# Two rows for a running maximum, and short attentions with diagonal blocks, split stores and one buffer per job

### What is the reference?

```python
# wide attention (stage 4), N = 256 queries, 1 + 1601 keys, HEADS = 16, DH = 64
q = split_heads(x @ Wq) * DH ** -0.5
k, v = split_heads(context @ Wkv), with the null key and value ahead
sim = jnp.einsum('bhid,bhjd->bhij', q, k)
out = softmax(sim) @ v, then @ Wout and a layer norm

# differential attention (stage 6), H = 16, DH = 8, S = 256
s0 = jnp.einsum('bhqd,bhkd->bhqk', q0, k0) * scale - bias + causal
s1 = jnp.einsum('bhqd,bhkd->bhqk', q1, k1) * scale - bias + causal
diff_weights = softmax(s0) - lamb * softmax(s1)
heads = jnp.einsum('bhqk,bhkd->bhqd', diff_weights, v)

# causal attention (stage 9), H = 16, D = 8, S = 256
attn = jnp.einsum('bhqd,bhkd->bhqk', q, k) / jnp.sqrt(jnp.float32(D))
attn = softmax(jnp.where(causal, attn, MASK_VALUE))
out = jnp.einsum('bhqk,bhkd->bhqd', attn, v)
```

### What was edited?

Four things are changed.

1. Wide attention: `top` gets two rows, used by units in turn. The first copy of a unit now waits for the turn of the unit before the last.
2. Short attentions, blocks: with two query and two key blocks of 128, `look_a` and `score_a` now make the two diagonal blocks of four heads (eight passes of 128 columns over two banks, with a mask pass in each bank) and `look_b` and `score_b` the block of late queries and early keys, which needs no mask. VectorE keeps the off-diagonal maxima in `off` and takes the minimum of the negated pair before the split.
3. Values: the probabilities of both blocks that see the early keys are read as one strided operand of 256 columns, so that 12 passes a round (24 records) become 8 (16 records).
4. Stores and buffers: SyncE stores only the high parts of chunk 0, then loads the queries. GpSimd stores the mid and low parts of chunk 0, loads the keys of the first sequence, and stores all of chunk 1. Each job has its own part buffer, so ScalarE no longer waits for stores. The mask constants are read into the space of `prob`.

```diff
         v = st.sb("v", [P, 2, len(tiles), 2 * P])
-        top = st.sb("top", [P, 2 * S])
...
+                            ins = pe.transpose(ps[:, bank, j * P:(j + 1) * P], top[:, key[1] % 2, j * P:(j + 1) * P],
+                                               ident[:, :])
                         ins.then_inc(ring_ready, 1)
...
+                        most = top[0:rows, u % 2, :].rearrange("p (e q) -> p e q", e=2)
                         if t == 0:
-                            if u:
-                                dve.wait_ge(ring_ready, plan.index["turn", u - 1] + 1)
+                            if u >= 2:
+                                dve.wait_ge(ring_ready, plan.index["turn", u - 2] + 1)
                             ins = dve.tensor_copy(most, got)
                         else:
...
+        self.pool_fixed(pool, 0)
+        self.store_chunk(pool, 0, (1, 2), self.stored)
+        self.load_side(pool, 0, 1, s["keys_loaded"])
+        for r in range(1, self.ring):
+            self.pool_fixed(pool, r)
+        self.store_chunk(pool, 1, (0, 1, 2), self.stored)
...
+    def store_chunk(self, eng, c, parts, done):
+        s = self.sem
+        cols = slice(c * 2 * BANK, (c + 1) * 2 * BANK)
+        for i, (chunk, r, side) in enumerate(self.jobs):
+            if chunk != c:
+                continue
+            for n in parts:
+                eng.wait_ge(s[("high_ready", "mid_ready", "low_ready")[n]], i + 1)
+                terms = [k for k, pair in enumerate(ORDER) if pair[side] == n]
+                step = terms[1] - terms[0] if len(terms) > 1 else 1
+                for e in range(2):
+                    dst = self.stack[r][side][e, terms[0]:terms[-1] + 1:step, :, cols].rearrange("r x t -> x r t")
+                    src = self.part[64 * e:64 * (e + 1), i, n, None, :].to_broadcast([64, len(terms), 2 * BANK])
+                    eng.dma_start(dst, src).then_inc(done[i], 16)
+
+    def wait_stored(self, eng, b):
+
+        for i, job in enumerate(self.jobs):
+            if job[0] == b // 4:
+                if b == 0:
+                    eng.wait_ge(self.stored_sp[i], 32)
+                    eng.wait_ge(self.stored[i], 64)
+                else:
+                    eng.wait_ge(self.stored[i], 96)
+
+    def load_side(self, eng, b, side, done):
+        if b % 4 == 0:
+            self.wait_stored(eng, b)
+        tile = (self.qst, self.kst)[side]
+        for x in range(self.sets):
...
-    def sp_store(self, sp, i):
-        s = self.sem
-        c, r, side = self.jobs[i]
-        cols = slice(c * 2 * BANK, (c + 1) * 2 * BANK)
-        for n, ready in enumerate(("high_ready", "mid_ready", "low_ready")):
-            sp.wait_ge(s[ready], i + 1)
-            terms = [k for k, pair in enumerate(ORDER) if pair[side] == n]
-            step = terms[1] - terms[0] if len(terms) > 1 else 1
-            for e in range(2):
-                dst = self.stack[r][side][e, terms[0]:terms[-1] + 1:step, :, cols].rearrange("r x t -> x r t")
-                src = self.part[64 * e:64 * (e + 1), i % 4, n, None, :].to_broadcast([64, len(terms), 2 * BANK])
-                sp.dma_start(dst, src).then_inc(self.stored[i % 4], 16)
-
-    def sp_chunk(self, sp, c):
-        mine = [i for i, job in enumerate(self.jobs) if job[0] == c]
-        for i in mine:
-            self.sp_store(sp, i)
-        for i in mine:
-            sp.wait_ge(self.stored[i % 4], 16 * 6 * (i // 4 + 1))
+                src = self.stack[x][side][e, :, :, b * S:(b + 1) * S].rearrange("r (d s) t -> (r d) s t", s=8)
+                eng.dma_start(self.slots_of(tile[64 * e:64 * e + len(ORDER) * HDS, b % self.ring, :, :], x),
+                              src).then_inc(done, 16)
...
     def run_sp(self, sp):
-        self.sp_chunk(sp, 0)
-        self.sp_load(sp, 0)
+        self.store_chunk(sp, 0, (0,), self.stored_sp)
+        self.load_side(sp, 0, 0, self.sem["stacks_loaded"])
         self.sp_load(sp, 1)
-        self.sp_chunk(sp, 1)
         for p in range(self.pairs):
             self.sp_rows(sp, p)
...
         if m % (2 * self.per_batch) == 0:
-            pe.wait_ge(s["stacks_loaded"], (b + 1) * self.loads * 16)
+            pe.wait_ge(s["stacks_loaded"], self.loads * 16 * (b + 1) - self.loads * 8)
+            if b == 0:
+                pe.wait_ge(s["keys_loaded"], self.loads * 8)
             if b < self.ring:
                 pe.wait_ge(self.fixed_loaded[b], self.fixed * 16)
         if m:
             pe.wait_ge(s["free_a"], m)
         for e in range(2):
-            pe.matmul(self.ps[:, e, :], self.eye[:, 0:P], self.later_last, start=True, stop=False)
-        for k in range(2):
+            pe.matmul(self.ps[:, e, :], self.eye[:, 0:P], self.later, start=True, stop=False)
+        for k, j in ((0, 0), (0, 1), (1, 0), (1, 1)):
             for e in range(2):
                 r0, r1 = 64 * e, 64 * e + self.rows
-                ins = pe.matmul(self.ps[:, e, k * S:(k + 1) * S], self.qst[r0:r1, ring, slot + k, P:S],
-                                self.kst[r0:r1, ring, slot + k, :], start=False, stop=k == 1)
+                own = slice(j * P, (j + 1) * P)
+                ins = pe.matmul(self.ps[:, e, (2 * k + j) * P:(2 * k + j + 1) * P], self.qst[r0:r1, ring, slot + k, own],
+                                self.kst[r0:r1, ring, slot + k, own], start=False, stop=k + j == 2)
         ins.then_inc(s["looked_a"], 1)
...
                 pe.wait_ge(s["free_b"], m)
-            pe.matmul(self.ps[:, 2, :], self.eye[:, 0:P], self.later[:, :], start=True, stop=False)
         else:
             pe.wait_ge(s["half_look"], m + 1)
         r0, r1 = 64 * e, 64 * e + self.rows
         for k in range(2):
-            ins = pe.matmul(self.ps[:, 2, (2 * e + k) * P:(2 * e + k + 1) * P], self.qst[r0:r1, ring, slot + k, 0:P],
-                            self.kst[r0:r1, ring, slot + k, 0:P], start=False, stop=e + k == 2)
+            ins = pe.matmul(self.ps[:, 2, (2 * e + k) * P:(2 * e + k + 1) * P], self.qst[r0:r1, ring, slot + k, P:S],
+                            self.kst[r0:r1, ring, slot + k, 0:P], start=True, stop=True)
         ins.then_inc(s["looked_b" if e else "half_look"], 1)
 
     def pe_score_a(self, pe, n):
@@ -3547,12 +3568,14 @@
         if n:
             pe.wait_ge(s["exp_a"], n)
         for e in range(2):
-            pe.matmul(self.ps[:, 3 + e, :], self.later[:, 0:P], self.eye_first, start=True, stop=False)
-        for k in range(2):
+            pe.matmul(self.ps[:, 3 + e, :], self.later[:, 0:P], self.eye, start=True, stop=False)
+        for k, j in ((0, 0), (0, 1), (1, 0), (1, 1)):
             for e in range(2):
                 r0, r1 = 64 * e, 64 * e + self.rows + PARTS
-                ins = pe.matmul(self.ps[:, 3 + e, k * S:(k + 1) * S], self.kst[r0:r1, ring, slot + k, 0:P],
-                                self.qst[r0:r1, ring, slot + k, :], start=False, stop=k == 1)
+                own = slice(j * P, (j + 1) * P)
+                ins = pe.matmul(self.ps[:, 3 + e, (2 * k + j) * P:(2 * k + j + 1) * P],
+                                self.kst[r0:r1, ring, slot + k, own], self.qst[r0:r1, ring, slot + k, own],
+                                start=False, stop=k + j == 2)
         ins.then_inc(s["scored_a"], 1)
 
     def pe_score_b(self, pe, n, e):
@@ -3561,14 +3584,17 @@
         if e == 0:
             if n:
                 pe.wait_ge(s["exp_b"], n)
-            pe.matmul(self.ps[:, 5, :], self.later[:, 0:P], self.eye[:, :], start=True, stop=False)
         else:
             pe.wait_ge(s["half_score"], n + 1)
         r0, r1 = 64 * e, 64 * e + self.rows + PARTS
         for k in range(2):
-            ins = pe.matmul(self.ps[:, 5, (2 * e + k) * P:(2 * e + k + 1) * P], self.kst[r0:r1, ring, slot + k, P:S],
-                            self.qst[r0:r1, ring, slot + k, P:S], start=False, stop=e + k == 2)
+            ins = pe.matmul(self.ps[:, 5, (2 * e + k) * P:(2 * e + k + 1) * P], self.kst[r0:r1, ring, slot + k, 0:P],
+                            self.qst[r0:r1, ring, slot + k, P:S], start=True, stop=True)
         ins.then_inc(s["scored_b" if e else "half_score"], 1)
+
+    def prob_of(self, n, col, cols):
+
+        return self.prob[:, n % 3 * 3 * BANK + col:n % 3 * 3 * BANK + col + cols]
 
     def pe_values(self, pe, n):
         s = self.sem
...
+        for kt in range(2):
             for k in range(4):
                 e, x = k % 2, k // 2
-                col = e * BANK + x * S + qt * P if kt == 0 else 2 * BANK + (2 * e + x) * P
-                ins = pe.matmul(self.ps[32 * k:32 * k + HDS + 1, 6, i * S + qt * P:i * S + (qt + 1) * P],
-                                self.vh[:, 2 * b + kt, first + k, :], self.prob[:, n % 3, col:col + P],
-                                start=(kt == 0), stop=(kt == qt))
+                off, own = (2 * e + x) * P, BANK + e * BANK + x * S
+                if kt == 0:
+                    step = own - off
```

(77 more changed lines are left out.)

19 lines of the change are left out of this document (7 added, 12 removed).

### What does the profiler show before the change?

How to read it: one execution, slowest core, us unless ns; L and a number is a source line. 1 busy time by engine, 2 the same in 40 slices (tenths; PEclk the granted TensorE clock), 3 DMA queues, 4 the chain that set the end, 5 groups by cost and what they waited for, 6 DMA issues and landing times. The chain is left out here.

```text
span 5407.0 us, 77657 instructions
## 1 busy us (share of the span) xinstructions
PE 4232.4 (78%) x29425; PEld 2213.8 (41%) x29507; DVE 3490.8 (65%) x5371; ACT 2440.3 (45%) x3320; POOL 1297.6 (24%) x963
## 2 busy tenths in 40 slices
PE   5630695999999999999994995894996586888872
PEld 3530234555555555555552332342443342222221
DVE  5469443676666667676665444566774456888867
ACT  2110241665565656565562222442564244777651
POOL 0000300455555555555553600000000000000000
PEclk5575797999999999999996997996997597999986
DMA  0010001000000000000001305314550315223200
GB/s 12 1 56 0 0 0 54 1 13 1 13 1 13 13 1 13 1 13 1 1 1 50 123 0 125 60 27 68 79 85 16 78 31 91 52 45 52 45 6 8
DMA packets 141075, 168.77 MB, mean 31 GB/s; under 512 B 19498, under 2 KB 110396, under 8 KB 139892
## 3 DMA queue, kind: packets, MB, share of 16 engines
q1 hardware_dynamic: 137812, 162.78, 14.4%
q0 software_dynamic: 1728, 1.08, 0.2%
q10 hardware_dynamic: 1184, 0.12, 0.0%
HBM read 126.36 MB, written 34.55 MB: 30 GB/s over the span
## 5 line engine op out<-in xcount | busy, mean ns | idle before, releaser
L2785 POOL TENSOR_TENSOR arena<-arena 128x512 f32<-128x512 f32 (+1 forms) x768 | 1094.9, 1426 | 889.1 <-ACT arena L2741 849.8
L2251 ACT ACTIVATE arena<-ps 128x1024 f32<-128x1024 f32 (+1 forms) x688 | 703.3, 1023 | 324.9 <-PE ps L2176 314.3
L2832 DVE TENSOR_TENSOR arena<-arena 128x1024 f32<-128x1024 f32 (+1 forms) x448 | 655.2, 1463 | 81.3 <-ACT arena L2768 81.3
L2269 DVE TENSOR_REDUCE arena<-ps 128x2 f32<-128x826 f32 (+1 forms) x576 | 564.6, 980 | 172.6 <-PE ps L2122 164.4
L2734 ACT ACTIVATE arena<-ps 128x1024 f32<-128x1024 f32 (+1 forms) x448 | 432.2, 965 | 435.9 <-PE ps L2660 435.8
L2808 DVE TENSOR_TENSOR arena<-ps,arena 128x512 f32<-128x512 f32 (+1 forms) x768 | 529.0, 689 | 98.4 <-ACT arena L2734 85.3
L2660 PE MATMUL ps<-arena 64*128 64x256 f32 (+1 forms) x3328 | 477.2, 400 | 105.9 <-DVE arena L2808 105.2
L2122 PE MATMUL ps<-arena 48*128 48x413 bf16 (+3 forms) x1920 | 435.6, 333 | 127.5 <-DVE arena L2269 65.9
L2674 PE MATMUL ps<-arena 128*64 128x256 f32 (+1 forms) x3328 | 460.3, 394 | 7.3 <-ACT arena L2741 7.2
L2644 PE MATMUL ps<-arena 128*128 128x256 f32 (+1 forms) x1664 | 462.1, 400 | 0.0
L2741 ACT ACTIVATE arena<-arena 128x1024 f32<-128x1024 f32 (+1 forms) x448 | 442.0, 987 | 15.5 <-DVE arena L2832 15.5
(11 more groups left out here) (639 smaller groups left out, 5880.3 us busy)
## 6 DMA issues: line engine op xcount, KB each, us to landing
arena<-ctx_parts SPq DMA_DIRECT2D x96, 200.1 KB
arena<-ctx_parts SPq DMA_DIRECT2D x192, 100.1 KB
arena<-in_ctx_feat SPq DMA_DIRECT2D x8, 1601.0 KB, 6.5
arena<-diff_att_stack SPq DMA_DIRECT2D x64, 192.0 KB, 5.7
arena<-in_ctx SPq DMA_DIRECT2D x16, 768.0 KB
ctx_parts<-arena SPq DMA_DIRECT2D x24, 400.2 KB, 3.7
arena<-in_w SPq DMA_DIRECT2D x1, 6416.0 KB, 17.7
arena<-in_ctx_feat SPq DMA_DIRECT2D x8, 800.5 KB, 6.1
```

Of the source, the lines that this page charges most:

```text
L2251: act.activation(self.prob[0:rows, u % 3, :], self.ps[0:rows, 2 * (u % 2):2 * (u % 2) + 2, :].rearrange("p n c -> p (n c)"), ACT.Exp).then ...
L2269: ins = dve.tensor_reduce(dst[:, :, j // 2], self.ps[:, 4:6, 0:hi - lo], AX.X, ALU.max)
L2785: pool.tensor_tensor(acc[0:rows, u % 2, :], before, sc[0:rows, u % 2, t, :], ALU.add).then_inc(added, 1)
L2832: dve.tensor_tensor(x, x, mb[0:rows, u % 2, None, :].to_broadcast([rows, n, 2 * S]), ALU.subtract).then_inc(sub_done, 1)
```

### What were the times without the change?

| | |
|---|---|
| median of 3 runs | 5413.99 us (5405.6 to 5418.93) |
| the profiled execution's own time | 5408.82 us |
| its span | 5407.0 us |
| TensorE busy | 4232.4 us (78%) |
| VectorE busy | 3490.8 us (65%) |
| ScalarE busy | 2440.3 us (45%) |
| GpSimd busy | 1297.6 us (24%) |
| hardware DMA queue of SyncE | 162.78 MB, 14.4% of 16 DMA engines' span |
| VectorE busy in the wide attention's slices | 6 to 7 tenths |
| mean granted TensorE clock | 0.879 of full speed |

### What was predicted before the run?

TensorE was taken to set the pace in the wide attention and the short attentions' rounds, with its wait for first maxima in their fronts. Terms -98 - 36 - 20 = -154 us gave 5260 us, 8 times in 10 between 5220 and 5315.

### What happened to the run time?

Change in run time: -3.2%.

The changed kernel takes 5243.44 us (median of 4 runs, 5232.56 to 5244.9) against 5415.05 us before (4 runs, 5405.6 to 5418.93): a ratio of 0.9681, 95% interval 0.9663 to 0.9699, or 171.6 us less. The profiled execution is the fastest of the four, 5232.56 us, with a span of 5230.8 us, so stretches read from its trace add up to 176.2 us less, not to 171.6.

A forecast was written before the change was run, and what follows sets the result against it.

The forecast's parts named there:

- The wide attention: Stretch from about 930 to 2840 us: TensorE's 63 waits of 1.67 us for the running maximum go nearly whole, -98 us.
- The rounds: Repeated TensorE-bound part of both short attentions: -0.4 us a round in some 92 full rounds, -36 us.
- two mask passes: Short attentions' rounds: two of six mask passes a round go, at 0.32 us each from start to start, -0.64 us.
- The cut passes: Short attentions' rounds: eight 128-column passes replace four of 256, about 0.44 us against 0.32, +0.12 us twice a round.
- The values: Short attentions' rounds: value passes, 0.85 us in 24 records, fall to 16 with the same columns, perhaps -0.05 us.
- The fronts: Start of each short attention: second chunk's stores no longer precede the first maxima in SyncE's queue, -14 and -6 us.
- The strongest way to a slower kernel: GpSimd issues slowly, both fronts grow some 80 us each, rounds gain nothing, wide wait moves: near 5480 us; slower given 0.02.

### Why was the prediction right, and where its steps were off?

The forecast was 5260 us, as 98 us from the wide attention's running maximum, 36 us from the rounds of the two short attentions and 20 us from their fronts. The kernel took 5243.44 us, ratio 0.9681 (0.9663 to 0.9699). The main cause of the gain is the second row of the wide attention's running maximum: with that row alone in the kernel before, it took 5295.12 us against 5407.89, ratio 0.9801 (0.9774 to 0.9827), 112.8 of the 171.6 us. The second cause is the mask passes that the short attentions no longer make: put back into the changed kernel, they cost 48 us.

**The wide attention: right, a little too small.** The forecast was that TensorE's 63 waits of 1.67 us for the running maximum would go, since VectorE's first copy of a unit need no longer wait for the turn of the unit before. They went, and the 63 units take 1791.3 us instead of 1904.0: 1.79 us less each. The term was sized at 98 us because some loss was allowed for; there was none. TensorE is now busy 1791.2 of these 1791.3 us, so no waiting is left to gain there; before it was busy 1800.2 of 1904.0. Of the 112.7 us gained, 103.7 are waiting and 9.0 are time that TensorE spends less on the same work, and that is where the 0.12 us a unit above the visible wait come from. VectorE had room, though its subtraction grew slower:

```profile
L2833 DVE TENSOR_TENSOR arena<-arena 128x1024 f32<-128x1024 f32 (+1 forms) x448 | 710.9, 1588 | 21.8 <-ACT arena L2769 21.8
```

It took 1463 ns on average before, now 1588. Most of this comes from the 64 short ones of the last tile (66x512), which went from 713 to 1374 ns; the 384 of full size went from 1589 to 1623. GpSimd is busy 1062.6 of the 1791.3 us, before 1050.0 of 1904.0, and of the short subtractions 62 now run wholly beside an addition of GpSimd, before one did. In the kernel before, 132 of the full-size subtractions ran with hardly an addition beside them and took 1221 ns on average; the 66 that ran wholly beside additions took 2000. The Trainium skill, "SBUF — State Buffer", section "Who interferes with whom", says that a VectorE instruction with two inputs in on-chip memory contends with a GpSimd instruction that reads there. The subtraction and the additions are such a pair, so the trace agrees with it, with 1221 against 2000 ns; no run here took one of them away.

**The rounds: right in direction, and the parts were mis-sized both ways.** The forecast took 0.64 us a round off for two mask passes, added 0.24 for cutting the passes of the diagonal blocks in half, took 0.05 off for the values, and so came to 0.4 us a round, 36 us (its terms add to 0.45, or 41 us in its 92 rounds). The rounds gave 51.0 us (28.2 in stage 6, 22.8 in stage 9). With the two mask passes alone put back they took 263.4 and 133.3 us, before the change 265.2 and 133.0: the masks make 49.5 of the 51.0 us, and the cut passes, the values and VectorE's added minimum next to nothing.

- The cut passes cost next to nothing, where 0.12 us twice was forecast. The forecast scaled eight passes from four that take 0.22 us, to 0.44; they take 0.24. With the masks put back the eight take 0.34, and the four of 256 columns took 0.32 in the same place before, so the cut itself costs 0.02 us. What ends a group of half-height passes matters: a pass over the whole array behind them adds 0.1 us. The four small passes from which the forecast scaled also stand before a full-height pass, so it counted these 0.1 us twice in its 0.44. For the same reason one mask pass costs about 0.42 us in all, not the 0.32 that start to start shows. The Trainium skill, "TensorEngine Tiling (Array Packing)", section "Key Properties", says that changing the tiling mode drains TensorE; this trace agrees, with 0.34 against 0.24 us for the same eight passes.
- The values gave nothing: in 12 passes instead of 8 the rounds kept 237.1 and 110.5 us (237.0 and 110.2), and the values of a round took 0.77 us against 0.78. The same columns pass through in both, and these set the time, not the number of passes.
- Against this, TensorE no longer fills the rounds alone. Its busy time in them fell by 62.0 us (251.64 to 211.53 in stage 6, 126.20 to 104.34 in stage 9), the rounds by 51.0. In stage 6 it now stands about 0.7 us in each second round (20.7 us in 28 waits), because the turn of the maxima shares a bank with outputs that VectorE is still reading; in stage 9 it stands 3.7 us so. The forecast said nothing of this. With the turn put later, that wait went and a wait for the DMAs that carry the maxima took its place (1.4 to 10.5 us in 150 us); stage 6 gained only 2.1 us, so two limits lie there next to each other. Behind such a wait of 2.8 us the clock fell as well (a pair of mask passes took 1.04 us instead of 0.60; mean granted clock 0.94 instead of 0.98). In stage 9, where no new wait came, the later turn gave 5.8 us.

**The fronts: near in size, wrong in reason.** The forecast gave 20 us because the 24 stores of the second chunk would no longer stand ahead of the first maxima in SyncE's queue. The fronts gave 15.6 us (12.6 in stage 6, 3.0 in stage 9). But with all stores issued by SyncE again they were 85.1 and 45.5 us, against 78.1 and 47.5: GpSimd's issuing is worth 7.0 us in one and seems to cost 2.0 in the other, where the fronts of kernels with the same stores and loads vary by as much. And 4.1 of the 7.0 us come before TensorE's first look (50.5 us into the stage instead of 54.6), from sharing the first chunk's stores, which the forecast took to be bound by transfer. The part buffers per job are worth at most half a microsecond up to the first look. The other 5.6 us of stage 6 come nearly all (5.4) from two waits of SyncE that the rewritten order drops, for loads and for stores to land (17.22 to 13.83 us over 16 loads, and 2.09 to 0.04 us after the stores). This last attribution is read from the traces; no run put the two waits back. In stage 9 the same two readings, 9.59 to 7.35 us over 8 loads and 2.03 to 0.05 us after the stores, make 4.2 of the 5.0 us between 50.5 and 45.5.

Why moving 24 issues off a queue gained so little: the forecast named the competition for the DMA engines and still underrated it. With the stores on GpSimd, 12 loads of SyncE take 34.30 us, with everything on SyncE 16 take 13.83. Held back until the first maxima had moved, the stores let the first score come 14.4 us earlier, at 63.7 us, and then cost 18.1 us in the rounds, where they met the next loads, TensorE stood 12.21 us for maxima, and the clock fell again behind that wait. That is what the Trainium skill, "DMA: Bandwidth & Descriptors", section "Issuing engines are not separate DMA queues", states: DMAs of all issuing engines run on the same 16 DMA engines and interleave, and a second issuer saves issue time alone. The trace agrees, with 34.30 against 20.26 us for the same 12 loads. But 20.26 us is still 1.7 us a load, against 0.9 with everything on SyncE; what else slows them, perhaps GpSimd's key loads and row moves at that time, stays open.

The strongest way to a slower kernel, very slow stores and key loads from GpSimd, did not come: GpSimd issued 24 stores in 14.09 us, where SyncE took 24.65.

### What carries over to other kernels?

A single-row buffer whose reader is on the bounding engine shows as a short, regular wait of that engine behind a long wait of another: multiply the short one (1.67 us) by its count (63), not the long one (5.9 us), and here slightly more than that came back (1.79 us each), since the bounding engine then had no waiting left. Count the changes between half-height and full-height passes on TensorE, not only the columns: a mask pass in between cost twice its columns. And before handing DMAs to a second issuing engine, ask whether issue time or the DMA engines are short: here the handover gave 7 us in one place and nothing certain in the other, with the first of the maxima and loads slowed by the very stores that had been moved away.

### What did the runs show of the hardware that was not expected?

- Eight bf16 passes of 128 columns, alternating between the two 64-row halves, took 0.24 us with a half-height pass behind and 0.34 with a full-height pass behind, where four of 256 columns took 0.32.
- GpSimd's queue issued 24 stores in 14.09 us, faster than SyncE's (24.65 us), but SyncE's issues then took 2.9 us each (34.30 us for 12) instead of 0.9 (13.83 us for 16).
- VectorE's subtraction of two tiles in on-chip memory (128x1024) took 1221 ns with hardly an addition of GpSimd beside it and 2000 ns wholly beside such additions.
- A wait of 2.83 us in TensorE's rounds was followed by a stretch at 1.2 GHz: the pair of mask passes took 1.04 us behind it, 0.60 before.
- The stages behind the last change, which no kernel here touches, took from 964.6 to 990.4 us in the profiled executions, a spread of 26 us; effects of a few us can only be told apart in the stretches of the trace that they touch.
